# The scores of a head pair, one pair further ahead in TensorE's queue (four transformer blocks on eight cores)

## The chip, the cores and the metric

The kernel runs on the eight cores of one Trainium2 chip. Each core takes two of the sixteen batch elements and works alone; the cores exchange nothing. The time is the device time of the slowest core in microseconds (us). Each core has five engines that run side by side with queues of their own: TensorE (PE; its weight loads are PEld), VectorE (DVE), ScalarE (ACT), GpSimd (POOL) and SyncE (SP, which issues the transfers).

## What is computed

The reference runs four blocks one after another on x of 16 x 256 x 512 (float32) with a context of the same shape. The change touches the first and the last, which have the same attention over 16 heads of width 32:

```python
# L0: keys and values from the normalized context
a = _layer_norm(audio_kv, ln_gamma, ln_beta)
Q = (hidden_states @ Wq.T)...   # 16 heads of 32
K = (a @ Wk.T)...
V = (a @ Wv.T)...
scores = einsum('bhtd,bhsd->bhts', Q, K) * scale
attn = softmax(where(mask, scores, -inf), axis=-1)
out = einsum('bhts,bhsd->bhtd', attn, V)
out = hidden_states + tanh(gate) * (out @ Wo.T)
...
# L3: queries from the normalized hidden states, biases added, then an MLP
x = layer_norm(hidden_states, ln1_w, ln1_b)
q, k, v = x @ q_w + q_b, ctx @ k_w + k_b, ctx @ v_w + v_b
...
hidden = out @ cproj_w + cproj_b + residual
return hidden + gelu(layer_norm(hidden, ln2_w, ln2_b) @ fc_w + fc_b) @ proj_w + proj_b
```

Between them lie L1, an attention with one head of width 512, and L2, a recurrent time mix with a channel mix.

## The kernel before, in words

`attention()` writes one program for each engine. It is built twice: as A (the first block, 33 to 135 us of the profiled span) and as E (the last, 471 to 572 us). Tile names begin with that letter. Every engine walks through the same order, written out by hand: turns c = 0 to 3 (`TURNS`), and in each turn steps s = 0 to 19 (`SLOTS`). Turn c does the projections of batch element c (`front(c, s)`), the heads of element c-1, one head for each step, and the output projection of element c-2 (`out_part`). So the first turn has projections alone (in A they are an opening of their own), the second has the heads of element 0 beside the projections of element 1, and the third has the heads of element 1 beside the output projection of element 0 (from step 4), with work of the next stage (`ahead`: in A the product of the weights of L1 from step 8, in E the front of the MLP: statistics at step 9, two transposes at steps 11 and 12, products from step 14). In the third turn some `fill` matmuls on an identity do no work of the computation; in both attentions they stand at steps 2 to 4, in E at steps 8 to 11 and 13 too.

A head h goes through the engines as follows. TensorE makes the scores of two heads at once (`scores(b, u)`, line 488, twelve matmuls for the pair u, heads 2u and 2u+1) into the banks `sb[h % 4]`; so there are four banks and two pairs fit. VectorE reads a head's bank in two halves, adds the mask, takes the minimum (`softmax`, line 815) and writes the result to `sm[h % 4]`. ScalarE takes the exponential of that (`exp`, line 689). Two steps later (`LAG`) TensorE transposes the head into the bank `tb` (`transpose_p`, line 504), and VectorE (line 825, even heads) or ScalarE (line 699, odd heads) copies it out (`copy_pT`). Every four heads TensorE multiplies with V (`values`, line 529). The row sums are inverted and spread in two halves (`spread_sums`, line 514) and `normalize` (line 943) applies them.

The waits around the scores are these. `scores` of pair g (counted through both elements) waits for `smin`, VectorE's report that pair g-2 has been read out of its banks:

```python
if g >= 2:
    PE.wait_ge(*smin(2 * HP * (g - 1)))
```

VectorE's `softmax` waits for the pair's scores (`qk`) and, from the fifth head on, for the transpose that frees `sm`. TensorE's transpose waits for the exponential (`exped`) and for the copy of the head before it out of `tb` (`pt_dve` or `pt_act`). VectorE's copy of head s-2 stands behind the softmax of head s in its queue, ScalarE's behind the exponential of head s.

In each step TensorE's order is: spread of the sums, scores (even steps), fills (third turn), transpose of head s-2, projections, output projection, values, work of the next stage.

Of the kernel before, what the change touches and what calls it, by code (L numbers as in the profile page):

```python
# [21 lines left out]
H = 16  # L22
# [63 lines left out]
def program(nc, d):  # L86
# [4 lines left out]
    with top:  # L91
# [76 lines left out]
        def fill(bank, n):  # L168

            for _ in range(n):  # L170
                PE.matmul(bank[:, 0:P], ident[:, :], ident[:, :], start=True, stop=True)  # L171
# [201 lines left out]
        def attention(ph, first, start, ahead):  # L373
# [3 lines left out]
            with ctx:  # L377
# [41 lines left out]
                HALF, HG, HP = H // 2, P // HD, 2  # L419
# [52 lines left out]
                def pe_program():  # L472
                    def scores(b, u):


                        g = b * (H // HP) + u
                        if u == 0:
                            PE.wait_ge(*loO(2 * b + 2))
                            PE.wait_ge(*loA(2 * b + 2))
                        if g >= 2:  # L480
                            PE.wait_ge(*smin(2 * HP * (g - 1)))
                        q, k = Qp[b % 2], Kp[b % 2]
                        for t in range(NT):
                            for j, (x, y) in enumerate(((0, 0), (0, 1), (1, 0))):
                                for i in range(HP):
                                    h = HP * u + i
                                    mine = slice(h % HG * HD, h % HG * HD + HD)
                                    ins = PE.matmul(sb[h % NS][:, t * T:(t + 1) * T], q[x][mine, h // HG, t * P:(t + 1) * P],  # L488
                                                    k[y][mine, h // HG, :], start=j == 0, stop=j == 2)
                        ins.then_inc(*qk.inc())  # L490

                    def transpose_p(b, h):

                        g = b * H + h
                        PE.wait_ge(*exped(g + 1))
                        if g:
                            PE.wait_ge(*(pt_dve((g + 1) // 2) if g % 2 else pt_act(g // 2)))
                        if h == SPREAD_AT:
                            PE.wait_ge(*spread_in(2 * b + 1))
                        elif h == 0 and b:  # L500
                            PE.wait_ge(*spread_in(2 * b))
                        for kt in range(NT):
                            for t in range(NT):
                                ins = PE.transpose(tb[:, kt * T + t * P:kt * T + (t + 1) * P],  # L504
                                                   sm[h % NS][:, t, kt * P:(kt + 1) * P], ident[:, :])
                        ins.then_inc(*tr.inc())

                    def spread_sums(b, c2):

                        PE.wait_ge(*spread_out(2 * b + c2 + 1))  # L510
                        PE.wait_ge(*pt_act((b * H + (H if c2 else SPREAD_AT)) // 2))
                        for c in range(2):
                            for t in range(NT):
                                ins = PE.transpose(tb[:, c * T + t * P:c * T + (t + 1) * P], spread[:, t, c * P:(c + 1) * P], ident[:, :])
                        ins.then_inc(*spread_T.inc())

                    def values(b, n):

                        g = b * H + n * HG
                        PE.wait_ge(*pt_dve((g + HG) // 2))  # L520
                        PE.wait_ge(*pt_act((g + HG) // 2))
                        if n == 0:
                            PE.wait_ge(*ev_v(2 * (b + 1)))
                        if n % 2 == 0 and (b or n):
                            PE.wait_ge(*normed(2 * b + n // 2))
                        for kt in range(NT):
                            for i in range(HG):
                                h = n * HG + i
                                ins = PE.matmul(ob[HD * i:HD * (i + 1), n % 2 * T:(n % 2 + 1) * T],
                                                V[b % 2][:, kt, h * HD:(h + 1) * HD], pT[(g + i) % NPT][:, kt, :],  # L530
                                                start=kt == 0, stop=kt == NT - 1)
                        ins.then_inc(*av.inc())
# [17 lines left out]
                    def opening():  # L550

                        all3 = ((0, 0), (0, 1), (1, 0))
                        for k in range(KC):
                            PE.wait_ge(*lo_o(k // 2 + 1))
                            PE.wait_ge(*wlo(split.ready(0, k)))
                            if k == KC - 1:
                                PE.wait_ge(*nrm(NT))
                                for c2 in range(2):
                                    xpose(raw, sb[c2], c2).then_inc(*xposed.inc())
                            quarter_T(wO, otherp, k, fb, all3, mmO)  # L560
                        for k in range(KC):
                            PE.wait_ge(*lo_a(k // 2 + 1))
                            PE.wait_ge(*wlo(split.ready(1, k)))
                            quarter_T(wA, aTp, k, sb[2:4], all3, mmA)
                        PE.wait_ge(*loO(2))
                        for k in range(KC):
                            PE.wait_ge(*wlo(split.ready(2, k)))
                            for t in range(NT):
                                ins = proj_N(fb[t], wv, aTp, t, k, 1, first=k == 0, last=k == KC - 1)
                                if k == KC - 1:  # L570
                                    ins.then_inc(*mmV.inc())
# [54 lines left out]
                    def out_part(o, s):  # L626


                        if s in (4, 6):
                            t = s // 2 - 2  # L630
                            if t == 0:
                                PE.wait_ge(*lo_t(2 * o + 2))
                                PE.wait_ge(*ev_v(2 * B if o + 2 >= B else 2 * (o + 2)))
                                if o == 0:
                                    PE.wait_ge(*wlo(split.ready(3)))
                            if o:
                                PE.wait_ge(*out(2 * o - 1 + t))
                            if o == B - 1:
                                ahead.last_bank(t)
                            proj_N(fb[t], wo, oTp, t, 0, 2, last=False)  # L640
                        elif s in (5, 7):
                            t = s // 2 - 2
                            proj_N(fb[t], wo, oTp, t, 2, 2, first=False).then_inc(*om.inc())
# [5 lines left out]
                    for c in TURNS:  # L649
                        for s in range(SLOTS):  # L650
                            heads = 0 <= c - 1 < B
                            if heads and s - LAG in (SPREAD_AT, H):
                                spread_sums(c - 1, (s - LAG) // H)
                            if heads and s < H and s % HP == 0:
                                scores(c - 1, s // HP)
                            if c == B and s in FILL_AT:
                                if s == 2:
                                    PE.wait_ge(*ev_v(2 * B))
                                elif s == 8:
                                    PE.wait_ge(*out(1))  # L660
                                elif s == 13:
                                    PE.wait_ge(*ahead.scaled(1))
                                fill(fb[0], FILL_AT[s])
                            if heads and LAG <= s < H + LAG:
                                transpose_p(c - 1, s - LAG)
                            if first and c == 0:
                                if s == 0:
                                    opening()
                            elif 0 <= c < B:
                                front(c, s)  # L670
                            if c >= 2:
                                out_part(c - 2, s)
                            if heads and s >= HG + LAG and (s - HG - LAG) % HG == 0:
                                values(c - 1, (s - HG - LAG) // HG)
                            if c >= B:
                                ahead.pe(s + SLOTS * (c - B))
# [2032 lines left out]
```

## Time and profile before

| | |
|---|---|
| three runs, us | 669.96, 674.85, 687.02 (median 674.85) |
| the profiled execution, us | 671.17 |
| its span on the slowest core (core 2), us | 669.4; the eight cores 660.2 to 669.4 |
| busy share of that span | PE 88%, PEld 69%, DVE 57%, ACT 39%, POOL 23% |
| mean granted TensorE clock | 0.933 on core 2, 0.939 to 0.951 on the others |

A row of the timeline gives the start, the duration and the number of instructions that were merged, and in brackets the idle time of the engine just before and what ended it. A matmul's end is modelled, and merged rows overlap a little. Granted clock 1.00 is the full 2.4 GHz of TensorE, 0.50 is 1.2 GHz.

### The profile page before, as it was taken

To read this page: it belongs to the slowest core of one execution; us is meant where nothing else is said; L and a number is where in the kernel's file an instruction comes from. 1 tells how busy PE (TensorE), PEld (TensorE's weight loads), DVE (VectorE), ACT (ScalarE), POOL (GpSimd) and SP (SyncE) were. 2 spreads that over 40 slices of the span, in tenths; PEclk is the share of its full clock that TensorE was granted. 3 is DMA by queue.
4 is the path that set the end of the run, shared out by engine and by line. 5 is a ranking of instruction groups with operands and counts; after the bars stand their busy time and mean duration, and the time that the engine had idled before them with its cause. 6 is when DMAs were issued, how large, how long until landed. Compare 5 with 4: busy or idle time off the path is not lost. (4 is left out here: it accounts for less than half of the span.)

```text
span 669.4 us, 9704 instructions; the slowest of 8 cores (660.2 to 669.4 us)
## 1 busy us (share of the span) xinstructions
PE 591.3 (88%) x3735; PEld 463.9 (69%) x3735; DVE 383.1 (57%) x768; ACT 262.6 (39%) x611; POOL 154.2 (23%) x92
## 2 busy tenths in 40 slices
PE   4879999979989988999847899989889989979997
PEld 4777777658977764767523684658767768957996
DVE  3765555422354579989987844846556572155211
ACT  3656495422221220132240112325575864456320
POOL 1000064001000126876653400001000352421000
PEclk9988999989998997789767979999999987998999
DMA  8500160008200355545668107010001900040000
GB/s 254 193 2 1 44 209 1 1 31 234 105 3 1 93 124 126 128 116 128 149 184 212 67 1 275 9 39 29 1 1 59 320 0 1 1 142 1 33 0 32
DMA packets 31230, 56.07 MB, mean 84 GB/s; under 512 B 5888, under 2 KB 10608, under 8 KB 31184
## 3 DMA queue, kind: packets, MB, share of 16 engines
q1 hardware_dynamic: 30032, 54.40, 28.1%
q10 hardware_dynamic: 1152, 1.05, 0.6%
q8 instruction: 30, 0.49, 0.3%
q14 instruction: 16, 0.13, 0.1%
HBM read 53.35 MB, written 2.10 MB: 83 GB/s over the span
## 5 line engine op out<-in xcount | busy, mean ns | idle before, releaser
L1133 POOL TENSOR_TENSOR weights_raw<-C_S,C_rT 128x1024 f32<-128x1024 f32 x31 | 66.4, 2142 | 53.6 <-DVE C_K L1613 52.3
L271 POOL TENSOR_TENSOR weights_lo<-weights_raw,weights_lo 128x2048 fp32r<-128x2048 f32 x6 | 27.4, 4589 | 122.8 <-ACT weights_lo L265 122.8
L1188 PE MATMUL vbank<-C_mix,weights_raw 128*128 128x256 f32 x192 | 47.3, 404 | 0.8 <-DVE C_mix L1539 0.8
L1188 PEld LDWEIGHTS vbank<-C_mix,weights_raw 128*128 128x128 f32 x192 | 38.5, 204 | 9.2 <-issue 1.9
L689 ACT ACTIVATE A_late_raw<-A_late_raw,A_smin 128x256 f32<-128x256 f32 x64 | 32.1, 503 | 30.4 <-DVE A_smin L815 30.2
L1603 DVE TENSOR_TENSOR weights_raw<-weights_raw,vbank 128x1024 f32<-128x1024 f32 x32 | 38.9, 1216 | 6.8 <-DMA weights_raw<-act_vT 6.6
L178 PE MATMUL bank<-E_sides_lo,weights_lo 128*128 128x256 f32 x312 | 41.7, 291 | 1.1 <-DVE E_sides_lo L359 1.1
L178 PEld LDWEIGHTS bank<-E_sides_lo,weights_lo 128*128 128x128 f32 x312 | 39.3, 197 | 2.6 <-DVE E_sides_lo L359 1.3
L689 ACT ACTIVATE E_late_raw<-E_late_raw,E_smin 128x256 f32<-128x256 f32 x64 | 32.1, 504 | 20.0 <-DVE E_smin L815 19.9
L815 DVE CUSTOM_DVE_ANT_0 A_late_raw<-vbank,A_late_raw 128x256 f32<-128x256 f32 x64 | 24.3, 420 | 27.1 <-PE vbank L488 27.0
L1623 DVE TENSOR_TENSOR_SCAN C_S<-bank,C_K 128x512 f32<-128x512 f32 x32 | 38.9, 1217 | 0.0
L815 DVE CUSTOM_DVE_ANT_0 E_late_raw<-vbank,E_late_raw 128x256 f32<-128x256 f32 x64 | 24.3, 420 | 20.4 <-PE vbank L488 20.4
L1299 PE MATMUL bank<-weights_raw,C_gather 128*32 128x256 f32 x256 | 23.5, 446 | 13.7 <-DVE C_yT L1630 8.5
L2539 DVE TENSOR_TENSOR F_hp_lo<-F_h,F_hp_hi 128x512 fp32r<-128x512 f32 x16 | 11.6, 738 | 34.4 <-ACT F_hp_hi L2525 34.4
L178 PE MATMUL bank<-A_sides_lo,weights_lo 128*128 128x256 f32 (+1 forms) x132 | 25.1, 345 | 2.5 <-DVE A_V L891 2.5
L504 PE MATMUL bank<-ident,E_late_raw 128*128 128x128 f32 x128 | 21.0, 288 | 6.0 <-ACT E_late_raw L699 4.1
L171 PE MATMUL vbank<-ident 128*128 128x128 f32 x184 | 24.4, 287 | 1.8 <-PEq L282 1.8
L171 PEld LDWEIGHTS vbank<-ident 128*128 128x128 f32 x184 | 22.6, 199 | 4.6 <-issue 4.6
L1613 DVE TENSOR_TENSOR C_K<-weights_raw 128x508 f32<-128x508 f32 x32 | 25.1, 785 | 0.0
L178 PEld LDWEIGHTS bank<-A_sides_lo,weights_lo 128*128 128x128 f32 x132 | 20.6, 206 | 4.8 <-issue 3.1
L504 PE MATMUL bank<-ident,A_late_raw 128*128 128x128 f32 x128 | 20.5, 283 | 3.2 <-DVE A_late_raw L825 2.4
L1299 PEld LDWEIGHTS bank<-weights_raw,C_gather 128*32 128x32 f32 x256 | 6.0, 117 | 24.8 <-issue 16.0
(369 smaller groups left out, 1422.0 us busy)
## 6 DMA issues: line engine op xcount, KB each, us to landing
weights_raw<-act_vT SPq DMA_DIRECT2D x32, 512.0 KB
weights_raw<-in_L_xattn_fc_w SPq DMA_DIRECT2D x3, 1024.0 KB, 10.2
E_late_raw<-in_L_xattn_proj_w SPq DMA_DIRECT2D x2, 1024.0 KB, 9.0
Z_raw<-in_xT SPq DMA_DIRECT2D x2, 512.0 KB, 10.3
A_raw<-in_ctx SPq DMA_DIRECT2D x2, 512.0 KB, 8.0
A_late_raw<-in_L_WqT SPq DMA_DIRECT2D x4, 256.0 KB, 6.6
A_late_raw<-in_L_WkT SPq DMA_DIRECT2D x2, 512.0 KB, 9.8
A_late_raw<-in_L_WvT SPq DMA_DIRECT2D x2, 512.0 KB, 10.5
```

Of the source, the lines that this page charges most:

```text
L171: PE.matmul(bank[:, 0:P], ident[:, :], ident[:, :], start=True, stop=True)
L178: ins = PE.matmul(out, lhs[x], rhs[y], start=first and i == 0 and j == 0, stop=last and i == n - 1 and j == 2)
L271: POOL.tensor_tensor(self.pairs[i][1], self.raws[i], self.pairs[i][0].bitcast(F32), ALU.subtract).then_inc(*self.lo.inc())
L504: ins = PE.transpose(tb[:, kt * T + t * P:kt * T + (t + 1) * P], sm[h % NS][:, t, kt * P:(kt + 1) * P], ident[:, :])
L689: ins = ACTE.activation(sm[h % NS][:, t, :], sm[h % NS][:, t, :], ACT.Exp, scale=-1.0, bias=smin_t[:, t, h:h + 1], accum_out=ssum[:, t, h: ...
L815: DVE.tensor_tensor_reduce(out=sm[h % NS][:, t, :], in0=sb[h % NS][:, t * T:(t + 1) * T], in1=mb[b % 2][:, :], scale=1.0, scalar=FMAX, op0 ...
L1133: engine.tensor_tensor(Vk[N % NV][:, :, :].rearrange("p j (t e) -> p j t e", e=2), Sx[N % NX][:, :, :, None].broadcast_to([P, JQ, TP, 2]), ...
L1188: ins = PE.matmul(bank[:, c * T:(c + 1) * T], w[:, k, m * P:(m + 1) * P], xT[:, k, :], start=k == 0, stop=k == KC - 1)
L1299: ins = PE.matmul(YB[32 * j:32 * (j + 1), G % 2 * T:(G % 2 + 1) * T], gather[:, q, :], Vk[N % NV][:, j, :], start=q == 0, stop=q == QN - 1)
L1603: DVE.tensor_tensor(Vk[N % NV][:, :, :], Vk[N % NV][:, :, :], kb[g // 2][:, None, g % 2 * T:(g % 2 + 1) * T].broadcast_to([P, JQ, T]), ALU ...
L1613: DVE.tensor_tensor(Kp[N % NX][:, :, 1:TP], v[:, :, 0:T - 2:2], v[:, :, 1:T - 2:2], ALU.add).then_inc(*paired_dve.inc())
L1623: DVE.tensor_tensor_scan(Sx[N % NX][:, :, :].rearrange("p j t -> p (j t)"), WB[:, :], Kp[N % NX][:, :, :].rearrange("p j t -> p (j t)"), 0 ...
```

## The change

At an even step s of a turn with heads, TensorE's queue gets the scores of pair s/2 + 1 where it got those of pair s/2. Step 0 gets both pair 0 and pair 1; step 14 gets none. The order on the other engines is not changed, nor are the waits' rules, the banks or the number of matmuls.

```diff
                             if heads and s - LAG in (SPREAD_AT, H):
                                 spread_sums(c - 1, (s - LAG) // H)
                             if heads and s < H and s % HP == 0:
-                                scores(c - 1, s // HP)
+                                if s == 0:
+                                    scores(c - 1, 0)
+                                if s + HP < H:
+                                    scores(c - 1, s // HP + 1)
                             if c == B and s in FILL_AT:
                                 if s == 2:
                                     PE.wait_ge(*ev_v(2 * B))
```

## Rows read from the trace of the kernel before

**Rows 1.** Busy time of TensorE, page part 1: us, share of span, instructions.

```profile
PE 591.3 (88%) x3735; PEld 463.9 (69%) x3735; DVE 383.1 (57%) x768; ACT 262.6 (39%) x611; POOL 154.2 (23%) x92
```

**Rows 2.** Waits of TensorE, 30 to 140 us: total us, times, longest.

```profile
PE bank L178 <- DVE A_V L891: 2.5, 1, 2.5
...
PE bank L504 <- DVE A_late_raw L825: 2.4, 3, 1.0
```

**Rows 3.** The same, 400 to 600 us.

```profile
PE bank L504 <- ACT E_late_raw L699: 4.1, 4, 2.7
```

**Rows 4.** VectorE: a wait (30 to 140 us), and a group of part 5.

```profile
DVE A_late_raw L815 <- PE vbank L488: 27.0, 12, 3.7
...
L815 DVE CUSTOM_DVE_ANT_0 E_late_raw<-vbank,E_late_raw 128x256 f32<-128x256 f32 x64 | 24.3, 420 | 20.4 <-PE vbank L488 20.4
```

**Rows 5.** Timeline of TensorE, second turns: start, us, line, operation, count, [wait].

```profile
32.76 0.98 PE L488 MATMUL vbank<-A_QK_lo 32*128 32x256 f32 x12 [0.74 <-DVE A_QK_lo L830]
...
36.22 4.60 PE L178 MATMUL bank<-A_sides_lo,weights_lo 128*128 128x256 f32 x24 [2.48 <-DVE A_V L891]
...
471.60 0.98 PE L488 MATMUL vbank<-E_QK_lo 32*128 32x256 f32 x12
...
473.73 3.14 PE L178 MATMUL bank<-E_sides_lo,weights_lo 128*128 128x256 f32 x24 [1.15 <-DVE E_sides_lo L359]
```

**Rows 6.** Timeline of ScalarE and TensorE, E's second turn, steps 4 and 6.

```profile
483.06 0.51 ACT L689 ACTIVATE E_late_raw<-E_late_raw,E_smin 128x256 f32<-128x256 f32 x1 [1.50 <-DVE E_smin L815]
...
486.50 0.63 PE L504 MATMUL bank<-ident,E_late_raw 128*128 128x128 f32 x4 [0.84 <-ACT E_late_raw L699]
```

**Rows 7.** Timeline of TensorE, start of E's third turn.

```profile
517.32 1.61 PE L171 MATMUL bank<-ident 128*128 128x128 f32 x12
...
518.76 0.66 PE L504 MATMUL bank<-ident,E_late_raw 128*128 128x128 f32 x4
...
519.26 1.28 PE L171 MATMUL bank<-ident 128*128 128x128 f32 x10
...
522.05 1.38 PE L171 MATMUL bank<-ident 128*128 128x128 f32 x10
...
523.58 0.63 PE L504 MATMUL bank<-ident,E_late_raw 128*128 128x128 f32 x4 [0.15 <-ACT E_late_raw L699]
```

**Rows 8.** Timeline of VectorE, start of E's third turn.

```profile
519.06 0.08 DVE L815 DVE_READ_ACCUMULATOR2_ANT E_smin<- 128x1 f32 x1
...
519.75 0.08 DVE L815 DVE_READ_ACCUMULATOR2_ANT E_smin<- 128x1 f32 x1
...
519.75 0.69 DVE L825 COPY E_late_raw<-bank 128x512 f32<-128x512 f32 x1
...
520.49 0.69 DVE L913 TENSOR_TENSOR E_late_lo<-E_late_raw,E_late_lo 128x512 fp32r<-128x512 f32 x1
```

**Rows 9.** Start of A's third turn, TensorE and VectorE.

```profile
82.08 1.60 PE L171 MATMUL bank<-ident 128*128 128x128 f32 x12
...
83.82 0.08 DVE L815 DVE_READ_ACCUMULATOR2_ANT A_smin<- 128x1 f32 x1
```

**Rows 10.** Timeline, end of E's third turn, TensorE and VectorE.

```profile
535.12 0.60 PE L504 MATMUL bank<-ident,E_late_raw 128*128 128x128 f32 x4
...
545.69 2.04 DVE L1887 TENSOR_TENSOR E_sides_lo<-E_sides_raw,E_sides_lo 128x512 fp32r<-128x512 f32 x1 [2.88 <-ACT E_sides_lo L1883]
...
553.60 1.09 PE L504 MATMUL bank<-ident,E_late_raw 128*128 128x128 f32 x4 [2.74 <-ACT E_late_raw L699]
...
556.49 4.32 PE L178 MATMUL bank<-E_sides_lo,weights_lo 128*128 128x256 f32 x24
```

**Rows 11.** Windows: busy time of each engine, granted clock, DMA; and one timeline row.

```profile
36.00:38.50 2.50, 2.29 (x13) 2.32 (x14) 2.04 (x10) 1.46 (x6) 0.00 (x0) 0.69 0.01 3
...
137.41 5.74 PE L178 MATMUL bank<-weights_lo,A_late_lo 128*128 128x512 f32 x24 [2.27 <-DVE A_late_lo L913]
...
138.00:144.00 6.00, 5.14 (x23) 3.92 (x21) 1.50 (x2) 0.00 (x0) 0.00 (x0) 1.00 0.00 0
```

## The prediction

> **What bounds the kernel now.** I read the busy shares first: TensorE is at 88% of the span [rows 1], so what counts is its own gaps and anything put in front of its queue. Next the waits of TensorE in the two stretches that the change touches. In the first attention (33 to 135 us, called A) it waits 2.5 us once for V and 2.4 us in three waits for a VectorE copy [rows 2]; in the second (471 to 572 us, called E) 4.1 us in four waits for ScalarE's copies, the longest 2.7 [rows 3], and 1.15 us for a VectorE split [rows 5]. None of these names the scores. Last the other side: VectorE's softmax waits for the scores 27.0 us in A and 20.4 us in E [rows 4]. These are the big numbers that an earlier score would remove, but they are idle time of an engine that is not the bound: they show that TensorE is late by its own work, and they are worth something only where the softmax, one or two steps on, ends a wait of TensorE.
>
> **The part that moves.** One pair of heads is 12 matmuls, 0.98 us [rows 5]; there are 8 pairs for each batch, 2 batches, 2 attentions. The number of matmuls is the same before and after, and no DMA, ScalarE or VectorE instruction moves. In each turn pair 1 goes from step 2 to step 0, pair 2 from step 4 to step 2, and so on; step 14 then issues none. What goes with a pair is its wait: the scores have four banks, two for a pair, so pair u+1 must wait until the softmax of pair u-1 has read them. Before, at step 2u, that wait asked for heads up to 2u-3; now it asks for heads up to 2u-1. It stands ahead of everything in the step: the fill matmuls, the transpose of head 2u-2, the projection pieces, and all later steps. ScalarE waits for those transposes with its copies, and VectorE too.
>
> **Second turn (batch 0's heads), a gain.** At step 0 TensorE does pair 0 (32.76 + 0.98 in A, 471.60 + 0.98 in E) and then stands still: 2.48 us until 36.22 in A, 1.15 us until 473.73 in E [rows 5]. Pair 1 fits into either gap and disappears from the later steps: -0.98 us in each attention, since the work behind the gap is dense. A little more comes in steps 4 to 6. There ScalarE idles 1.50 us for the softmax of head 4 and then runs late, so that the transpose of head 4 waits 0.84 us for its copy [rows 6]. With pair 2 issued two steps earlier the exponential of head 4 isn't late any more; but head 5's softmax still stands behind VectorE's copy of head 2, which follows a transpose, so only part of it goes. I take 0.5 us of the 0.84 in E and 0.4 in A, whose waits there are of the same kind [rows 2]; the bounds are 0 and 0.84.
>
> **Third turn (batch 1's heads), a loss.** Here steps 0 to 3 hold nothing for TensorE but scores, fills and transposes. Before, pairs 0 and 1 run together, then the first fill starts at 517.32 and lasts until 518.76, when the transpose of head 0 can start at once [rows 7]. Now pair 2 stands ahead of that fill and needs the softmax of heads 0 and 1. VectorE reports head 1 at 519.06 + 0.08 = 519.14 [rows 8], because head 0, a normalization and head 1 follow each other there. So TensorE waits 519.14 - 517.32 = 1.82 us, does pair 2 (to 520.12), and only then the fill, 518.76 - 517.32 = 1.44 us, which had been there to cover the wait for head 0 and now covers nothing: 521.56. Transpose of head 0, 0.50 us to 522.06. Fill and transpose of head 1: in the old order 519.26 to 522.05 with one pair of scores in it [rows 7], so 2.79 - 0.98 = 1.81, to 523.87. Pair 3 then needs head 3, whose softmax stands behind VectorE's copy of head 0 (released by the transpose, 521.56 + 0.66 = 522.22) with 0.69 and a split with 0.69 [rows 8]; its own two halves take 0.77, as head 2's did (519.06 to 519.75 + 0.08): 524.37. TensorE waits 0.50, does pair 3 to 525.35, and a fill of 1.53 (522.05 to 523.58): the transpose of head 2 starts at 526.88 where it started at 523.58 [rows 7]. **That is 3.3 us**, with one pair of scores more behind it.
>
> In A the same order meets the same numbers: fill at 82.08, head 1 reported at 83.82 + 0.08 = 83.90, again 1.82 us [rows 9]. From there to 132 us A is dense on TensorE, so the pair done early is given back at step 14: net 3.3 - 0.98 = 2.3 us. In E it is not given back. The end of E's third turn hangs on a chain that begins with the transpose of head 6 (535.12) and runs through VectorE's and ScalarE's work for the MLP front to the transpose of head 12, which waits 2.74 us until 553.60 [rows 10]. The softmax of head 12 in that chain stands behind a split at 545.69 that waits 2.88 us for ScalarE, not for scores [rows 10]. The pair saved before 553.60 only makes this wait longer: E loses 3.3.
>
> In all later even steps of both turns I price the new wait at nothing. What covers it is the projection work between: in A VectorE waited 12 times for scores, 27.0 us, so 2.25 us each time [rows 4]; by that much its softmax is ahead of TensorE there. If the cover were gone it would cost what the third rival says.
>
> A rule on the first wait: the Trainium skill (Perfetto Trace Analysis, Optimization Strategy) says that the same gap coming back on the engine that should be saturated can mean too little PSUM for the next tile. By it the longer lead would bring the gap back in every pair, and the time would be the third rival's; the rows of this kernel show it at the two places above.
>
> **Sum.** A: -0.98 - 0.4 + 2.3 = +0.9. E: -0.98 - 0.5 + 3.3 = +1.8. Together +2.7 us. The profiled execution took 671.17 us (span 669.4 and 1.8 around it), so 673.9; against the median of the three runs, 674.85, it would be 677.6. The runs shown lie 17 us apart, and the profiled one stands 3.7 under their median. I take **676 us**, between the two.
>
> **Rivals.**
> First, faster: the earlier scores let VectorE and ScalarE run ahead and the chain at E's end shortens. It would give the 2.74 us of the last wait and the lower clock behind it (24 matmuls in 4.32 us [rows 10] against 3.14 [rows 5], 1.2 us): 671.17 + 2.7 - 3.9 = 670. Against it: the wait in that chain is for ScalarE [rows 10]. For it: VectorE no longer waits for scores in the steps before it. Chance 0.13.
>
> Second, the clock: after A's gap of 2.48 us the granted clock was 0.69 in the next 2.5 us, between its levels of 1.2 and 2.4 GHz, and 24 matmuls took 4.60 us where E's took 3.14 after a gap of 1.15 [rows 5, 11]: 1.5 us. But the gap of about 2.3 us before 137.41 left it at 1.00 [rows 11]. If the new waits of 1.82 us bring it to 1.2 GHz in both attentions, the fills and transposes behind them take up to twice as long: 2 to 3 us each, +7 to +9 in all, 678 to 680 on the profiled time and 684 on the median. The Trainium skill (TensorE: Matmul & The Clock Gate, HAM oscillation) says that waits which come back in a loop can cost the clock each time. Shorter gaps in A's second turn could also save the 1.5. Chance 0.24.
>
> Third, slower by more: VectorE is not ahead of TensorE in the dense steps, and each pair's wait holds the queue. The place is pairs 2 to 7 of four turns without the four priced above, 20 pairs; the price one copy of 0.69 us [rows 8] that stands ahead of the softmax: 13.8 us and the 2.7, 688. It decides from the point where the softmax of head 2u-1 ends after TensorE's arrival at step 2u; VectorE's idle 27.0 and 20.4 us for scores [rows 4] say that it doesn't. Chance 0.04.
>
> Fourth, no effect: the gaps that take in pair 1 and the new waits cancel, or VectorE's order (softmax behind a copy that waits for a transpose) keeps every time as it was: 671 to 674. Chance 0.11. The forecast keeps 0.48.
>
> **How the numbers follow.** From below, the third turns cost 2.8 gross (no second wait) and E gives its pair back, and the second turn in A keeps its clock: 1.8 + 1.8 - 2.0 - 0.9 - 1.5 = -0.8, 670.4; with the first rival's 3.9 it is 666.5. From above, the second rival on the median: 684. I give 667 to 685. Two per cent (13 us) is about what a measurement of this kernel can tell from no change; only the third rival goes past it, and no case of mine on the other side: slower 0.04, faster 0.01 for what I don't see, within 0.95.
>
> **What would show it.** In the new profile: in both second turns 24 matmuls of scores together ahead of the first projection, the wait for V about 1 us shorter, and pair 7 gone from step 14. In both third turns a wait of TensorE on line 488 for the softmax (line 815) of near 1.8 us between pairs 1 and 2, a second of half a microsecond before pair 3, and the first fill behind it. VectorE's wait for scores well under 27.0 and 20.4. The chain at E's end unchanged in length. I am wrong if waits for the softmax come in other steps, if E's last stall shrinks, or if the clock falls behind the new waits.

## The result and the profile after

The changed kernel took 678.69 us (median of five runs, 677.71 to 678.9), the kernel before 669.96 us beside it. The ratio is 1.0114 with a 95% interval of 1.0069 to 1.0159, so 4.6 to 10.7 us more on 670. The profiled executions had spans of 669.4 and 677.2 us, both with core 2 as the slowest. In the executions of the experiments one or two neighbouring pairs of cores often needed some 15 us more between the two attentions, whatever the kernel (on cores 2 and 3 of the first run below the granted clock stood at 0.81 for about 130 us in all), so below I compare stages, and whole times only between runs in which no core's mean granted clock lay under 0.92.

The waits of TensorE on core 2, changed kernel (total us, times, longest); the lines below the edit moved by three, so 818 is the softmax (815 before), 828 and 702 the copies (825 and 699). First A, answering to [rows 2], then E, answering to [rows 3]:

```profile
PE vbank L488 <- DVE A_smin L818: 2.3, 2, 1.8
PE bank L178 <- DVE A_V L894: 1.4, 1, 1.4
...
PE bank L504 <- ACT E_late_raw L702: 4.8, 4, 3.8
...
PE vbank L488 <- DVE E_smin L818: 1.8, 1, 1.8
```

The two new lines are the waits for the softmax. The wait for V is 1.1 us shorter [rows 2]. VectorE's side, answering to [rows 4]:

```profile
DVE A_late_raw L818 <- PE vbank L488: 3.1, 1, 3.1
...
DVE A_late_raw L828 <- PE bank L504: 30.4, 15, 3.9
```

VectorE hardly waits for scores any more, 3.1 us instead of 27.0. But it now waits 30.4 us for the transposes, one instruction further on, where it waited 4.9 before: TensorE was the bound and still is. The line of the kernel before, same window:

```profile
DVE A_late_raw L825 <- PE bank L504: 4.9, 4, 2.1
```

The timeline of TensorE in the second turns, answering to [rows 5] (start, us, matmuls in the row, idle before):

```profile
34.65 1.33 PE L488 MATMUL vbank<-A_QK_lo 32*128 32x256 f32 x24
...
37.36 3.10 PE L178 MATMUL bank<-A_sides_lo,weights_lo 128*128 128x256 f32 x24 [1.39 <-DVE A_V L894]
...
472.75 1.33 PE L488 MATMUL vbank<-E_QK_lo 32*128 32x256 f32 x24
...
474.87 3.14 PE L178 MATMUL bank<-E_sides_lo,weights_lo 128*128 128x256 f32 x24 [0.79 <-DVE E_sides_lo L359]
```

Pairs 0 and 1 stand together (24 matmuls) in the gap that had 2.48 and 1.15 us of idle time. The start of E's third turn on core 2, answering to [rows 7]:

```profile
520.60 0.58 PE L488 MATMUL vbank<-E_K_hi,E_Q_hi 32*128 32x256 f32 x2 [1.82 <-DVE E_smin L818]
...
522.17 2.93 PE L171 MATMUL bank<-ident 128*128 128x128 f32 x12
...
524.89 1.06 PE L504 MATMUL bank<-ident,E_late_raw 128*128 128x128 f32 x4
...
525.75 2.00 PE L171 MATMUL bank<-ident 128*128 128x128 f32 x10
...
530.24 0.60 PE L504 MATMUL bank<-ident,E_late_raw 128*128 128x128 f32 x4
```

The wait of 1.82 us is there. Behind it each matmul takes about twice its time: the fill 2.93 us (1.61 before), the transpose of head 0 1.06 (0.66). The same place in A on core 6, in the same execution:

```profile
77.76 0.39 PE L488 MATMUL vbank<-A_K_hi,A_Q_hi 32*128 32x256 f32 x2
...
80.90 0.38 PE L488 MATMUL vbank<-A_K_hi,A_Q_hi 32*128 32x256 f32 x2 [1.81 <-DVE A_smin L818]
...
81.80 1.60 PE L171 MATMUL bank<-ident 128*128 128x128 f32 x12
...
83.24 0.60 PE L504 MATMUL bank<-ident,A_late_raw 128*128 128x128 f32 x4
...
85.91 0.38 PE L488 MATMUL vbank<-A_K_hi,A_Q_hi 32*128 32x256 f32 x2 [0.52 <-DVE A_smin L818]
...
86.81 1.38 PE L171 MATMUL bank<-ident 128*128 128x128 f32 x10
...
88.03 0.60 PE L504 MATMUL bank<-ident,A_late_raw 128*128 128x128 f32 x4
```

The same wait, then a fill of 1.60 us: here the clock held. The windows show it (columns as in [rows 11], the granted clock third from the end): the first row is core 2 in A, the second core 2 in E, both behind the wait, the last core 6 in A.

```profile
84.00:87.50 3.50, 3.50 (x20) 3.39 (x19) 0.00 (x0) 1.71 (x6) 0.00 (x0) 0.58 1.00 255
...
522.00:528.00 6.00, 6.00 (x34) 5.77 (x30) 2.01 (x7) 1.68 (x6) 0.00 (x0) 0.56 1.04 315
...
84.00:89.00 5.00, 4.49 (x42) 4.02 (x41) 3.48 (x12) 3.45 (x7) 0.00 (x1) 1.00 0.99 348
```

0.58 and 0.56 lie near the lower of the two levels, 1.2 GHz, and 1.00 is 2.4 GHz.

The timeline gives stages for each core: the second turn from the attention's first scores to the first scores of its third turn, A's third turn from there to the last transposes of sums (line 514), E's to the first of these (step 12; by then the changed kernel has done one pair of scores more). In us, with the number of cores in brackets where they differ:

| | A second | A third | E second | E third to step 12 |
|---|---|---|---|---|
| before | 43.9 (4), 45.5 to 48.1 (4) | 52.6 to 52.7 | 44.4 to 45.9 | 28.1 |
| after | 42.9 to 43.0 (5), 44.0 to 48.9 (3) | 54.3 (4), 55.9 (1), 56.9 (3) | 43.3 to 46.3 | 30.9 (3), 33.3 to 33.4 (5) |

The third turns have two prices: +1.7 and +2.8 us where the clock held, and 2.6 and 2.5 us more where it fell (1.6 on one core in A, core 2).

### The profile page after: what moved, and what is told of

Same layout as the page of the kernel before. It is cut to its first block and busy times, and to the rows that moved or that the text cites. A ratio compares the mean times of both kernels' runs of the same rounds, so it can differ in the third digit from the quotient of the medians.

```text
span 677.2 us, 9704 instructions; the slowest of 8 cores (665.5 to 677.2 us)
## 1 busy us (share of the span) xinstructions
PE 595.0 (88%) x3735; PEld 468.0 (69%) x3735; DVE 383.5 (57%) x768; ACT 261.2 (39%) x611; POOL 153.8 (23%) x92
## 5 line engine op out<-in xcount | busy, mean ns | idle before, releaser
L692 ACT ACTIVATE A_late_raw<-A_late_raw,A_smin 128x256 f32<-128x256 f32 x64 | 31.9, 501 | 30.1 <-DVE A_smin L818 30.0
L692 ACT ACTIVATE E_late_raw<-E_late_raw,E_smin 128x256 f32<-128x256 f32 x64 | 31.9, 501 | 25.8 <-DVE E_smin L818 25.7
L828 DVE COPY E_late_raw<-bank 128x512 f32<-128x512 f32 x16 | 11.0, 691 | 37.7 <-PE bank L504 37.7
L828 DVE COPY A_late_raw<-bank 128x512 f32<-128x512 f32 x16 | 11.1, 691 | 30.4 <-PE bank L504 30.4
L178 PE MATMUL bank<-A_sides_lo,weights_lo 128*128 128x256 f32 (+1 forms) x132 | 23.6, 329 | 1.4 <-DVE A_V L894 1.4
L504 PEld LDWEIGHTS bank<-ident,E_late_raw 128*128 128x128 f32 x128 | 14.9, 146 | 12.2 <-ACT E_late_raw L692 6.1
```

The lines of the kernel that those rows point to most:

```text
L178: ins = PE.matmul(out, lhs[x], rhs[y], start=first and i == 0 and j == 0, stop=last and i == n - 1 and j == 2)
L692: ins = ACTE.activation(sm[h % NS][:, t, :], sm[h % NS][:, t, :], ACT.Exp, scale=-1.0, bias=smin_t[:, t, h:h + 1], accum_out=ssum[:, t, h: ...
```

## The experiments

The theory after the result: a new wait of 1.8 us in each third turn, a fill behind it that covers nothing, and on about half of the cores the lower clock behind that wait. The slowest of eight cores pays all of it. The rivals: the order alone costs the 7.6 us (queue theory), or the untouched stretch between the attentions got longer because it starts at another moment (middle theory; its median over the cores was 333.7 us before and 337.2 after).

**Each turn alone.** Second turn alone:

```diff
 if heads and s < H and s % HP == 0:
-    scores(c - 1, s // HP)
+    if c == B:
+        scores(c - 1, s // HP)
+    else:
+        ... (the longer lead)
```

> The longer lead is kept in the second turn of both attentions alone; the third turn has the old order. Clock theory (the loss sits in the third turn: new waits, a fill that covers nothing, and the lower clock behind the wait): about 0.9 to 1.0 us less than before in each attention, so 1.5 to 2 us faster than before, ratio 0.997, and no wait of TensorE for the softmax in the third turn. Middle theory (everything between the attentions gets slower because it starts at another moment): the stretch from A's end to E's start is some 3 us longer here too, ratio 1.001 or above. Third theory (VectorE isn't ahead in the dense steps): waits for the softmax in the second turn, no gain.

It was measured three times; of the other two:

> The longer lead in the second turn alone, once more and with more rounds, since the first measurement fell on a disturbed chip. A's second turn 43.0 us (43.9 before), E's 44.6 (45.5), third turns as before: 1.5 to 2 us faster than before, ratio 0.997. If the middle stretch takes it back: 1.000.

> The longer lead in the second turn alone, for the time of the whole. By the stages (A 95.6 us, E 98.0 on most cores): 2 us under before, ratio 0.996 to 0.998.

A's third turn was 52.6 to 52.7 us on all 24 cores, as before; A's second turn 42.9 to 43.3 on the 15 cores where the clock held in it; E's step 12 came after 28.1. At the places of the new waits TensorE doesn't wait for the softmax, and the granted clock was 1.00 in the first 20 us of both third turns on all 24 cores, as it was before. None of the three gave a ratio. The whole times that can be compared are 667.19 us against 670.92 to 672.65 for the kernel before (first run), and 667.94 and 670.9 against 669.53 to 674.18 (third), none in the second: the expected sign, but too few for a size. The middle stretch had a median of 335.2 us in the third, between the 333.7 of before and the 337.2 of the changed kernel; the cores of one execution spread there by 7 us (330.7 to 338.1 before), so this doesn't settle the middle theory. The gain of the second turn is shown in the stages (about 1.0 and 1.1 us), not in the whole.

Third turn alone, the condition turned round (`c < B`):

> The longer lead in the third turn of both attentions alone; the second turn has the old order. Clock theory: 1.65 us more in A and 2.8 in E where the clock holds, 4.2 and 5.7 where it falls, which the slowest of eight cores will show: 8 to 10 us over before, ratio 1.012 to 1.015, above the changed kernel by the second turns' 1 to 2 us. Queue theory: 4.5 us over before, ratio 1.007.

Ratio 1.029 (1.0165 to 1.0415), more than either theory expected, but four of the eight profiled cores spent 349 to 353 us in the middle stretch, which this doesn't touch; so the ratio says nothing of the cause. The stages: A's third turn 54.3 us on two cores, 55.4 on three, 56.8 on three; E to step 12 30.9 on five, 32.4 to 33.3 on three. The price of the order and that of the clock are there without the second turn's lead; a fall costs from 1.0 us (A, three cores) to 2.5 here.

**The wait filled.** Eight fills in TensorE's way while it would wait; order and late fill stay:

```diff
+    if c == B and s == 2:
+        PE.wait_ge(*ev_v(2 * B))
+        fill(fb[0], 8)
     if s + HP < H:
         scores(c - 1, s // HP + 1)
```

> The changed kernel with eight more fill matmuls (about 1.9 us at the full clock) ahead of the third turn's pair 2, so that TensorE works where it waited 1.8 us; the order and the fill behind it stay. Clock theory: the granted clock stays at 1.00 behind that place on all cores; A from its third turn to its end 54.3 to 54.6 us on all eight cores (56.9 nowhere), E 56.0 to 56.6 (59 nowhere, unless the clock falls at E's last wait); the time 2.5 to 4 us over before, ratio 1.004 to 1.006. Queue theory (the loss is the order and the late fill alone): nothing changes against the changed kernel, ratio 1.011.

Run again for the whole time:

> The changed kernel with eight more fills ahead of the third turn's pair 2, once more for the time of the whole, which the first measurement couldn't give. By the stages of the first run (A 97.4 us, E 100.9 on most cores, against 96.6 and 99.0 before): 2 to 3 us over before, ratio 1.003 to 1.005, the clock at 1.00 behind that place on all eight cores. If the changed kernel's 1.011 comes back, the clock isn't the larger part.

The start of A's third turn on core 3 of the first run:

```profile
80.28 2.05 PE L171 MATMUL bank<-ident 128*128 128x128 f32 x16
...
83.17 1.60 PE L171 MATMUL bank<-ident 128*128 128x128 f32 x12
...
84.61 0.60 PE L504 MATMUL bank<-ident,A_late_raw 128*128 128x128 f32 x4
...
87.28 0.39 PE L488 MATMUL vbank<-A_K_hi,A_Q_hi 32*128 32x256 f32 x2 [0.52 <-DVE A_smin L821]
```

The first row is the added fill, the second the old one behind pair 2, now at full speed. The windows of all cores, first the changed kernel from 80 to 92 us (cores 3, 4 and 6), then this one from 77 to 92 (cores 3, 4 and 6):

```profile
80.00:92.00 12.00, 10.19 (x72) 9.46 (x69) 6.01 (x24) 7.14 (x20) 0.00 (x0) 0.72 0.88 283
...
80.00:92.00 12.00, 11.25 (x73) 10.56 (x74) 5.52 (x22) 7.68 (x22) 0.85 (x1) 0.72 0.80 245
...
80.00:92.00 12.00, 10.59 (x86) 9.23 (x88) 6.86 (x29) 9.97 (x28) 3.00 (x1) 1.00 0.81 251
```

```profile
77.00:92.00 15.00, 14.01 (x140) 12.18 (x141) 7.98 (x32) 10.22 (x29) 1.64 (x1) 1.00 0.85 281
...
77.00:92.00 15.00, 14.48 (x141) 12.42 (x140) 8.09 (x33) 10.91 (x31) 2.65 (x1) 1.00 0.90 277
...
77.00:92.00 15.00, 14.26 (x141) 12.37 (x142) 8.08 (x33) 10.21 (x31) 1.87 (x1) 1.00 0.91 256
```

The clock is 0.72, 0.72 and 1.00 above, 1.00 on all eight cores below. A's third turn took 54.4 us on all 16 cores of the two runs, E to step 12 30.9 to 31.0 on all 16: the upper values of the changed kernel (56.9, 33.4) are gone, its lower ones (54.3, 30.9) stay. So in these stages the clock's share is shown, 2.6 and 2.5 us on the cores where it fell, and the order's, 1.7 and 2.8. The whole time didn't follow: 1.0142 (1.0051 to 1.0233) where I had expected 1.003 to 1.005. But of the three runs behind that ratio only the profiled one compares, with 676.76 us against 669.53 to 674.18 for the kernel before; in the first measurement it is one run too, 673.47 against 670.92 to 672.65. In the profiled execution (span 675.0) core 2 lost its time where the added fills aren't: 47.3 us in A's second turn (42.9 to 43.3 on six cores) and 341.8 in the middle. In the mean over its eight cores the span is 667.2 us, against 663.8 for the profiled execution of the kernel before and 671.9 for that of the changed kernel. This agrees with the clock's share, but it is one execution each: that the share comes back in the time of the slowest core is not shown.

**The fill moved.** The same with the old fill of six moved there, and none behind pair 2:

> The changed kernel with the third turn's first fill (six matmuls, 1.44 us) moved ahead of pair 2, where it covers most of the wait. Clock theory: the wait falls from 1.8 to about 0.4 us, the clock stays, the fill is no longer paid behind the wait; A's third turn 52.9 to 53.2 us (52.6 before, 54.3 to 56.9 after), E's 54.8 to 55.3; with the second turns' 1.9 us gain it comes out within 1 us of before, ratio 0.998 to 1.002. Queue theory: 1.4 us less in each attention than the changed kernel, ratio about 1.007.

Ratio 0.9995 (0.9965 to 1.0025). The waits on core 0 are 0.28 and 0.52 us:

```profile
84.80 0.38 PE L488 MATMUL vbank<-A_K_hi,A_Q_hi 32*128 32x256 f32 x2 [0.28 <-DVE A_smin L821]
...
88.44 0.38 PE L488 MATMUL vbank<-A_K_hi,A_Q_hi 32*128 32x256 f32 x2 [0.52 <-DVE A_smin L821]
```

A's third turn is 52.9 us on all eight cores, E to step 12 29.5 (28.1 before): the clock held on all. To its last transposes of sums E took 55.5 to 55.8 us, above the expected 54.8 to 55.3. Three matters at once then (the wait's cover, the late fill, the clock) make up nearly all of the loss, as the clock theory said; this run doesn't part them.

**The wait alone.** The kernel before with `PE.wait_ge(*smin(2 * (H * (B - 1) + HP)))` after pair 1 in the third turn, no scores moved:

> The kernel before, in its old order of scores, with one bare wait more: in the third turn TensorE waits after pair 1 for the softmax of heads 0 and 1, ahead of the first fill. No scores move. Clock theory: a wait of 1.8 us again, A's third turn 52.6 + 1.8 = 54.4 us on cores where the clock holds and about 57 on those where it falls, E's 53.5 + 1.8 = 55.3 and about 58; cores of both kinds in one run; 4 to 9 us over before, ratio 1.006 to 1.013. If the order of the scores makes the loss and not the wait: ratio 1.000 to 1.002.

The fill behind the wait in the timeline of TensorE, A, core 3:

```profile
82.77 1.60 PE L171 MATMUL bank<-ident 128*128 128x128 f32 x12 [1.81 <-DVE A_smin L817]
```

The wait is 1.81 us again. A's third turn took 53.9 us (+1.2, half a microsecond less than expected) on seven cores and 55.4 on one, E to step 12 29.4 (+1.3) and 30.8 once. So the wait, without any move, makes 1.2 of the order's 1.7 us in A; in E it makes 1.3 of 2.8, and 0.9 of the rest is the pair that the changed kernel has done earlier by step 12. The whole time is one run, 677.02 us against one of 671.41 before, inside the expected 4 to 9 us. But the clock fell on one core of eight in each attention, and not on four or five: the wait alone doesn't explain how often it falls.

**The normalization moved** on VectorE behind head 1's softmax (`s == 1` for `s == 0`), in the changed kernel:

> The changed kernel with VectorE's normalization at the start of the third turn behind head 1's softmax instead of ahead of it. If the new wait is what the prediction says (two softmaxes and a normalization of 0.6 us in VectorE's queue), it falls from 1.82 to 1.2 us; A's third turn 53.7 us and E's 55.7 where the clock holds, and fewer cores see the clock fall; ratio 1.003 to 1.009. If the wait is set by something else it stays at 1.8.

The timeline of TensorE in A, core 2, pair 2 and the fill behind it:

```profile
80.91 0.38 PE L488 MATMUL vbank<-A_K_hi,A_Q_hi 32*128 32x256 f32 x2 [1.21 <-DVE A_smin L818]
...
81.97 2.93 PE L171 MATMUL bank<-ident 128*128 128x128 f32 x12
```

The wait is 1.21 us, as expected; where the clock held A's third turn was 53.7 us (four cores). But on the other four it was 55.3 to 56.3, and E to step 12 was 30.3 on four cores and 31.8 to 31.9 on four, so a third less waiting didn't spare the clock; the fill of 2.93 us is one of those. That part of the expectation was wrong. The whole time is one run, 676.64 us against one of 671.41.

**A version that beats both.** The second turn's lead, and in the third turn the old order, but with pairs 0 and 1 issued at the end of the second turn ahead of the spread of the sums, no fill at step 2, and the normalization later:

```diff
+if c == B - 1 and s == H + LAG:
+    for u in range(2):
+        scores(c, u)
 if heads and s - LAG in (SPREAD_AT, H):
     spread_sums(c - 1, (s - LAG) // H)
...
-FILL_AT = {2: 6, 3: 5, 4: 5}
+FILL_AT = {2: 0, 3: 5, 4: 5}
```

> The second turn's longer lead, and in the third turn the old order but for pairs 0 and 1, which are issued at the end of the second turn ahead of the spread of the sums, in the wait of 0.78 us there; the first fill of the third turn (six matmuls) is left out, since the transpose of head 0 finds its softmax done, and the normalization on VectorE stands behind head 1's softmax. Expected: no wait of TensorE for the softmax; second and third turn together 2 to 3 us shorter in each attention than before, 3 to 6 us in all, ratio 0.991 to 0.996. In A less, if the weights' splits on GpSimd for the product at step 8 end last then. Rival: without the first fill the transpose of head 1 waits, the clock falls, and it comes out at 1.000 or above.

Again:

> The version with pairs 0 and 1 of the third turn issued at the end of the second, once more for the time of the whole: by the first run 0.9875 (0.981 to 0.994); by its stages 4 to 6 us under before, ratio 0.991 to 0.994, and under the version with the second turn's lead alone.

Ratios 0.9875 (0.9808 to 0.9942) and 0.9923 (0.9875 to 0.9971). None of the runs behind the first can be compared with the kernel before in the sense above, so I rest on the second: five such runs of 664.61 to 668.02 us against seven of 669.53 to 674.18. There A's second and third turn together took 93.8 to 93.9 us on six cores (96.6 on four cores before), E from its second turn to step 12 of its third 69.6 to 69.7 on four (72.5 to 72.6 on three): 2.8 to 2.9 us less in each, as expected, and TensorE waits for no softmax. What each of the parts of this version is worth was not tested. TensorE at the border of the turns in A, core 4 of the first run, and then the kernel before on core 2:

```profile
77.36 0.65 PE L514 MATMUL bank<-ident,A_late_raw 128*128 128x128 f32 x4
...
77.94 1.07 PE L529 MATMUL bank<-A_late_raw,A_V 128*32 128x256 f32 x16
...
79.73 0.63 PE L504 MATMUL bank<-ident,A_late_raw 128*128 128x128 f32 x4 [0.71 <-ACT A_late_raw L699]
```

```profile
79.26 0.63 PE L514 MATMUL bank<-ident,A_late_raw 128*128 128x128 f32 x4 [0.78 <-ACT A_late_raw L699]
```

The transpose of sums (before: a wait of 0.78 us) now starts without a wait, behind the scores, and the transpose of head 0 waits 0.71 us for its exponential, shorter than the fill that is gone.

## Why the prediction was right or wrong, point by point

- **Direction and range** held: within 2%, a loss, 678.69 in 667 to 685. The size of the sum did not: +2.7 us was forecast, +7.6 came (1.0114 on 670). That 676 lies nearer to 678.69 than this is luck: it was taken between sums on 671.17 and on 674.85, and the kernel before took 669.96 beside the result.
- **Second turn**: pair 1 fits into both gaps, shown. The term was -1.4 and -1.5 us; measured about -1.0 and -1.1. The step that missed is the half microsecond in steps 4 to 6: in E it does come (that wait went from 0.84 to 0.38 us) and is then for the most part given back, since in step 14 the transpose no longer stands behind a pair and waits 0.35 us for ScalarE's copy. I had looked at the step where the copy gets earlier and not at the one where its cover goes. The two transposes in the changed kernel's timeline, core 2, and then step 14 before:

```profile
487.12 0.63 PE L504 MATMUL bank<-ident,E_late_raw 128*128 128x128 f32 x4 [0.38 <-ACT E_late_raw L702]
...
507.86 0.63 PE L504 MATMUL bank<-ident,E_late_raw 128*128 128x128 f32 x4 [0.35 <-ACT E_late_raw L702]
```

```profile
505.54 0.98 PE L488 MATMUL vbank<-E_QK_lo 32*128 32x256 f32 x12
...
506.45 0.66 PE L504 MATMUL bank<-ident,E_late_raw 128*128 128x128 f32 x4
```

- **Third turn, the waits**: 1.82 and 0.50 us forecast, 1.81 to 1.82 and 0.52 measured (the second only where the clock was not still low); the first fill behind the first of them, as said. The gross cost was put at 3.3 us and is 2.76 (core 6: head 2's transpose 10.27 us after the turn's first scores, 88.03 - 77.76, against 523.58 - 516.07 = 7.51 before in E): I had taken 1.53 us for the last fill from rows that held a wait, and it took 1.22 (86.81 to 88.03); and each pair took 0.90 to the start of what follows, not 0.98.
- **E doesn't give the pair back**: held. The transpose of head 12 waits 3.79 us instead of 2.74 [rows 10], and E pays 2.8 to step 12 where A pays 1.7 in all. To its last transposes of sums E's third turn took 53.5 us on four cores before (51.9 to 54.6 on the others) and 56.0 to 56.2 on the three cores of the changed kernel whose clock held at the first wait. In TensorE's timeline of the changed kernel, core 2:

```profile
560.22 1.09 PE L504 MATMUL bank<-ident,E_late_raw 128*128 128x128 f32 x4 [3.79 <-ACT E_late_raw L702]
```

- **The clock**: the step that failed. The forecast left it at 1.00 behind the new waits and gave the other case, "+7 to +9 in all", a chance of 0.24. The fall came, on four of eight cores in A and five in E, at 2.4 to 2.6 us each on all of them but one (1.6). At the full clock the four stages sum to -1.0 + 1.7 - 1.1 + 2.8 = +2.4, near the forecast; with both falls it is 2.4 + 2.6 + 2.5 = +7.5. That this meets the 7.6 so closely is in part luck: on core 2, the slowest of both profiled executions, the third turns are 3.2 (A) and 4.8 us (E, to its last transposes of sums) longer, the second turns 2.9 shorter and 0.2 longer, and the rest, which the change doesn't touch, 2.4 longer. The rows shown before held one gap with the clock gone and one with it kept, and for a time that is the slowest of eight cores such odds are nearly a certainty in one place. The Trainium skill (TensorE: Matmul & The Clock Gate, HAM oscillation) has this cost for waits that come back in a loop. Here the first wait of 1.8 us alone was enough on about half of the cores: the fill right behind it took 2.93 us there and 1.60 elsewhere.
- **First and third rival**: E's last wait grew, and the waits for the softmax stand only at the two places named, not in each pair. The Trainium skill (Perfetto Trace Analysis, Optimization Strategy) reads a gap that keeps repeating as a possible sign of too little PSUM. The trace doesn't bear this out for the longer lead: the gap stands at two places of a turn, 1.82 and 0.52 us, and TensorE waits for the softmax in none of the dense steps.
- **Open**: the middle stretch, 3.5 us longer in its median (333.7 to 337.2), which no edit touches. On core 2, the slowest of both, it was 338.1 and 337.0, so it isn't the slowest core's loss. But in the mean over the eight cores, whose spans grew by 8.1 us, the four stages add 5.3 and the middle 2.6; the middle theory is not excluded as a part of it. Open too is how often the clock falls at a given wait.

## What to carry to other kernels

A longer lead in an in-order queue can move a wait to an earlier place, ahead of whatever had covered it: look for the stage with the least work between two issues, and put the cover ahead of the wait. An engine's idle time for a product is no gain if the engine that makes it is the bound. On several cores price each new gap of TensorE with the lower clock behind it, since one of the cores is likely to have met it.

## What the runs showed of the hardware

- The same wait of 1.8 us in one execution left the granted clock at 1.00 on four cores and brought it down on four (A) and on five (E). A wait of 1.2 us brought it down on four of eight in each attention. The bare wait of 1.8 us with fills behind it brought it down on one of eight in each attention. With fills in the wait it stayed at 1.00 on all eight cores of two executions, in both attentions. What sets these odds isn't settled.
- A fall made its stage 1.0 to 2.6 us longer: 1.6 to 2.6 in the changed kernel, 1.0 to 2.5 with the third turn alone, 1.5 with the bare wait, 1.6 to 2.6 with the normalization moved.
